# Making the mask on ScalarE, and the low part of the transposed context on VectorE

**Profiler page.** The page is one execution under the profiler, slowest core; times in us unless marked ns, Lnnn a source line. Parts: engine busy times, 40 slices in busy tenths (PEclk is TensorE's granted clock), DMA queues, the critical chain, the costliest instruction groups (busy, mean ns, idle before and its releaser), DMA issues. The chain is left out here.

```text
span 1461.7 us, 27031 instructions
## 1 busy us (share of the span) xinstructions
PE 1286.1 (88%) x8625; PEld 1184.3 (81%) x8625; DVE 1077.9 (74%) x2504; ACT 615.4 (42%) x1207; POOL 721.3 (49%) x739
## 2 busy tenths in 40 slices
PE   4899888798989889898997989899469999999997
PEld 4899788788878878887887888788359999999896
DVE  3687877877788787778778778877447777877684
ACT  3455454444544444443544445354113333333331
POOL 5546455554555655564555546553405434553252
PEclk7999999999999999999999999999679999999999
DMA  5876533345244334525333442523032123222300
GB/s 169 262 235 185 186 127 116 127 132 172 89 164 138 129 127 133 172 88 176 136 117 126 129 170 90 184 101 101 18 132 85 62 89 108 96 72 72 101 33 11
DMA packets 96664, 181.20 MB, mean 124 GB/s; under 512 B 8624, under 2 KB 76566, under 8 KB 96464
## 3 DMA queue, kind: packets, MB, share of 16 engines
q1 hardware_dynamic: 90448, 166.31, 34.6%
q0 software_dynamic: 6144, 14.09, 2.6%
HBM read 149.38 MB, written 33.82 MB: 125 GB/s over the span
## 5 line engine op out<-in xcount | busy, mean ns | idle before, releaser
L881 PE MATMUL outp<-ctx_hi,probsT_hi 128*128 128x256 f32 (+1 forms) x832 | 248.5, 299 | 0.0
L518 ACT ACTIVATE probsT_hi<-turn 128x512 fp32r<-128x512 f32 (+1 forms) x256 | 132.4, 517 | 263.1 <-PE turn L935 260.4
L882 PE MATMUL outp<-ctx_lo,probsT_hi 128*128 128x256 f32 (+1 forms) x832 | 236.9, 285 | 0.0
L883 PE MATMUL outp<-ctx_hi,probsT_lo 128*128 128x256 f32 (+1 forms) x832 | 236.7, 284 | 0.0
L935 PE MATMUL turn<-ident,probs 128*128 128x128 f32 (+1 forms) x832 | 144.9, 289 | 83.5 <-DVE probsT_lo L638 76.9
L881 PE MATMUL scores<-ctxT_hi,qkT_hi 128*128 128x402 f32 x512 | 205.8, 402 | 4.0 <-DVE rowmax L721 2.0
L935 PEld LDWEIGHTS turn<-ident,probs 128*128 128x128 f32 (+1 forms) x832 | 100.8, 146 | 115.3 <-DVE probsT_lo L638 97.7
L882 PE MATMUL scores<-ctxT_lo,qkT_hi 128*128 128x402 f32 x512 | 183.8, 359 | 0.0
L883 PE MATMUL scores<-ctxT_hi,qkT_lo 128*128 128x402 f32 x512 | 183.4, 358 | 0.0
L1196 ACT ACTIVATE hid_hi<-hid 128x512 fp32r<-128x512 f32 x128 | 81.0, 633 | 243.0 <-DVE hid L1244 243.0
L661 DVE TENSOR_SCALAR mask_add<-mask_in 128x1601 bf16<-128x1601 int32 x64 | 183.0, 2859 | 0.2
(11 more groups left out here) (159 smaller groups left out, 3287.3 us busy)
## 6 DMA issues: line engine op xcount, KB each, us to landing
mask_in<-in_mask_BxSxS_ik SPq DMA_DIRECT2D x64, 800.5 KB, 4.5
ctxT_lo_raw<-in_ctx_1024T SPq DMA_DIRECT2D x32, 804.0 KB, 7.2
room<-in_L_ffn_w SPq DMA_DIRECT2D x16, 1024.0 KB, 5.8
ctx_lo_raw<-in_ctx SPq DMA_DIRECT2D x16, 896.0 KB, 7.8
ctx_lo_raw<-in_ctx SPq DMA_DIRECT2D x16, 640.0 KB
slots<-blank SPq DMA_DIRECT2D x8, 1040.0 KB, 10.2
rows<-slots SPq DMA_DIRECT2D x16, 520.0 KB, 3.5
room<-in_x SPq DMA_DIRECT2D x16, 512.0 KB, 5.1
```

What stands on the lines that cost most here:

```text
L518: a.activation(out, in_, kw.pop("func", ACT.Copy), **kw).then_inc(S["turn_evac"], 1)
L881: mm(out, w_hi, m_hi, start=first, stop=False)
L882: mm(out, w_hi, m_lo, start=False, stop=False)
L883: return mm(out, w_lo, m_hi, start=False, stop=last)
```

**Starting point.**

- median of three runs: 1463.17 us
- the profiled execution: 1463.5 us, span 1461.7 us
- mean granted TensorE clock: 0.956
- TensorE busy: 1286.1 us, 88%
- VectorE busy: 1077.9 us, 74%
- GpSimd busy: 721.3 us, 49%
- ScalarE busy: 615.4 us, 42%
- DMA: 181.20 MB, mean 124 GB/s

**Task.**

```python
Q = layernorm(x) @ Wq + bq
K = ctx @ Wk + bk
V = ctx @ Wv + bv
scores = einsum('bik,bjk->bij', Q, K) / 16
scores = where(mask == 0, -inf, scores)        # mask: (16, 512, 1601) int32
context = einsum('bij,bjk->bik', softmax(scores), V)
x = x + layernorm(context) * gamma + beta
# then: router logits, argmax over 8 experts, two matmuls per expert, x = x + out
```

**Change tried.** The mask operation goes from VectorE to ScalarE. It is done a step earlier: in step `t`, right behind the exponential of tile `t`, ScalarE makes the mask of tile `t + 1`, as relu(1e30 - 1e30 x mask), which the score reduction now subtracts. The scaling by 1/16 moves from the exponential into the reduction, and the two one-column operations behind the reduction become one. GpSimd no longer makes `ctxT_lo`; VectorE does, at the end of its steps with `r` 0 and 1, in one instruction of 1608 elements each. GpSimd keeps `ctx_lo`, now with one instruction for a half where there were three or four (and the 65 remaining rows).

```diff
@@ GpSimd
             def low_part(at, par, r):
-                if r < KT:
-                    pool.wait_ge(S["ctxT_hi_done"], at.count(lambda t: KT * (t // QT + 1) + r + 1))
-                    for c in range(NC):
-                        sl = slice(c * CW, c * CW + CW)
-                        last = g.tensor_tensor(out=ctxT_lo[par][:, r, sl], in0=ctxT_raw[par][:, r, sl],
-                                               in1=ctxT_hi[par][:, r, sl].bitcast(F32), op=ALU.subtract)
-                    last.then_inc(S["ctxT_lo_done"], 1)
-                else:
+                if r >= KT:
                     j0, j1 = HALVES[r - KT]
                     full = min(j1, JF)
                     pool.wait_ge(S["ctx_hi_done"], at.count(lambda t: 2 * (t // QT + 1) + r - KT + 1))
-                    for j in range(j0, full, 2):
-                        js = slice(j, min(j + 2, full))
-                        last = g.tensor_tensor(out=ctx_lo[par][:, js, :], in0=ctx_raw[par][:, js, :],
-                                               in1=ctx_hi[par][:, js, :].bitcast(F32), op=ALU.subtract)
+                    last = g.tensor_tensor(out=ctx_lo[par][:, j0:full, :], in0=ctx_raw[par][:, j0:full, :],
+                                           in1=ctx_hi[par][:, j0:full, :].bitcast(F32), op=ALU.subtract)
@@ ScalarE
+            def mask_prep(at):
+
+                act.wait_ge(S["mask_in"], at.count(lambda t: 16 * (t + 2)))
+                a.activation(mask_neg[:, 0:SK], mask_in[:].bitcast(U32), ACT.Relu, bias=masked[:], scale=-MASKED) \
+                    .then_inc(S["mask_ready"], 1)
...
-                    a.activation(probs[:], probs[:], ACT.Exp, bias=negmax[:, t % 2:t % 2 + 1], scale=SCALE,
+                    a.activation(probs[:], probs[:], ACT.Exp, bias=negmax[:, t % 2:t % 2 + 1],
                                  accum_out=rowsum[:, t % 2:t % 2 + 1]).then_inc(S["exp_done"], 1)
+                if tile_ok(t + 1):
+                    mask_prep(at)
@@ VectorE
-            def mask_prep(at):
-
-                dve.wait_ge(S["mask_in"], at.count(lambda t: 16 * (t + 1)))
-                TS(mask_add[:, 0:SK], mask_in[:], 0.0, MASKED, ALU.is_equal, ALU.mult) \
-                    .then_inc(S["mask_ready"], 1)
+            def ctxT_low(at, par, k):
+
+                dve.wait_ge(S["ctxT_hi_done"], at.count(lambda t: KT * (t // QT + 1) + k + 1))
+                TT(out=ctxT_lo[par][:, k, :], in0=ctxT_raw[par][:, k, :],
+                   in1=ctxT_hi[par][:, k, :].bitcast(F32), op=ALU.subtract).then_inc(S["ctxT_lo_done"], 1)
...
-                if tile_ok(t):
-                    mask_prep(at)
                 if tile_ok(t - 1):
                     probs_low(at, 0)
...
                     v.tensor_tensor_reduce(out=probs[:].rearrange("p (c w) -> p c w", c=NC), in0=scores[:, :, 0:CW],
-                                           in1=mask_add[:].rearrange("p (c w) -> p c w", c=NC), scale=1.0,
-                                           scalar=-3e38, op0=ALU.add, op1=ALU.max,
+                                           in1=mask_neg[:].rearrange("p (c w) -> p c w", c=NC), scale=SCALE,
+                                           scalar=-3e38, op0=ALU.subtract, op1=ALU.max,
...
-                    STT(out=fullmax[:, o:o + 1], in0=rowmax[:, o:o + 1], scalar=SCALE, in1=kb,
-                        op0=ALU.mult, op1=ALU.add).then_inc(S["max_full"], 1)
-                    dve.wait_ge(S["max_full"], at.count(lambda t: t + 1))
-                    TT(out=negmax[:, o:o + 1], in0=kb, in1=fullmax[:, o:o + 1], op=ALU.subtract) \
-                        .then_inc(S["max_neg"], 1)
+                    STT(out=negmax[:, o:o + 1], in0=rowmax[:, o:o + 1], scalar=kb, in1=kb,
+                        op0=ALU.add, op1=ALU.subtract, reverse1=True).then_inc(S["max_neg"], 1)
...
+                if batch_ok(b + 1) and r < KT:
+                    ctxT_low(at, (b + 1) % 2, r)
```

More of the change, by code:

```diff
@@ L48 @@
 EPS = 1e-5
-MASKED = -1e30
+MASKED = 1e30
 NOWHERE = 65536.0
@@ L227, in attention @@
         mask_in = sb("mask_in", [P, SK], I32)
-        mask_add = sb("mask_add", [P, SKP], BF16)
+        mask_neg = sb("mask_neg", [P, SKP], BF16)
+        masked = sb("masked", [P, 1])
         probs = sb("probs", [P, SKP])
@@ L236, in attention @@
         rowmax = sb("rowmax", [P, 2])
-        fullmax = sb("fullmax", [P, 2])
         negmax = sb("negmax", [P, 2])
@@ L290, in attention @@
                      "x_in ctxT_in0 ctxT_in1 ctx_in0 ctx_in1 mask_in xres_in0 xres_in1 xres_in2 xres_in3 "
-                     "scores_full mask_ready max_raw max_full max_neg exp_done sum_inv "
+                     "scores_full mask_ready max_raw max_neg exp_done sum_inv "
                      "out_full attn_ready ctxT_hi_done ctxT_lo_done ctx_hi_done ctx_lo_done xres_beta "
@@ L298, in attention @@
             S[name] = sem(name)
-        MET = (S["consts"], 9)
+        MET = (S["consts"], 10)
         store_done = [S["store0"], S["store1"]]
@@ L416, in _ @@
             g.memset(halves[:], -0.5).then_inc(S["consts"], 1)
-            g.memset(mask_add[:, SK:SKP], MASKED).then_inc(S["consts"], 1)
+            g.memset(mask_neg[:, SK:SKP], MASKED).then_inc(S["consts"], 1)
+            g.memset(masked[:], MASKED).then_inc(S["consts"], 1)
             g.iota(rank[:], pattern=[[0, QT], [-1, EXPERTS]], base=EXPERTS, channel_multiplier=0,
@@ L421, in _ @@
                    allow_small_or_imprecise_dtypes=True).then_inc(S["consts"], 1)
-            pool.wait_ge(S["consts"], 7)
+            pool.wait_ge(S["consts"], 8)
             g.affine_select(out=ident[:], in_=ident[:], compare_op=ALU.not_equal, fill=1.0, base=0,
@@ L546, in _ @@
             a.activation(wv_hi[:], wv[:], ACT.Copy).then_inc(S["wv_hi_set"], 1)
+            act.wait_ge(S["consts"], 10)
+            def mask_prep(at):
+                act.wait_ge(S["mask_in"], at.count(lambda t: 16 * (t + 2)))
+                a.activation(mask_neg[:, 0:SK], mask_in[:].bitcast(U32), ACT.Relu, bias=masked[:], scale=-MASKED) \
+                    .then_inc(S["mask_ready"], 1)
             def step(at):
@@ L614, in _ @@
             TT, TS, STT = v.tensor_tensor, v.tensor_scalar, v.scalar_tensor_tensor
-            dve.wait_ge(S["consts"], 9)
+            dve.wait_ge(S["consts"], 10)
             dve.wait_ge(S["blank_set"], 3)
@@ L883, in three @@
                 return mm(out, w_lo, m_hi, start=False, stop=last)
-            pe.wait_ge(S["consts"], 9)
+            pe.wait_ge(S["consts"], 10)
             pe.wait_ge(S["wqk_in"], 64)
```

**After the run.** The kernel now needs 4.2% less time.

The kernel after the change takes 1405.01 us in the median of four runs (1403.82 to 1405.87), beside 1466.51 us for the kernel before in four: ratio 0.958 (0.954 to 0.961). The forecast was 1416 us, in a range from 1385 to 1448. The profiled execution has a span of 1402.0 us, 59.7 less than the 1461.7 of before, where the prediction's sum had 47 less.

What follows compares the result with a forecast made beforehand. TensorE was held back mainly in quarter 1, by VectorE's mask shut out while GpSimd subtracts. Thirteen batches fall from 64.0 to 59.7 us (56 less), undisturbed parts lose 9, net 47 off 1463: 1416 us, range 1385 to 1448.

Steps and rivals of the forecast that it cites:

- The stall of quarter 1: A batch's second step: VectorE's mask waits behind four GpSimd subtractions; the next low half of probabilities starts 5 us late.
- A clean step: A step near the end with none of next batch's work: grows by 0.88 us, from 12.19 to 13.07.
- The wait for `xn2T`: TensorE waiting for ScalarE's `xn2T` evacuation ahead of the router logits: about 0.9 us in quarters 0, 1 and 3.
- `ctxT_lo` on VectorE: End of quarters 0 and 1: one VectorE subtraction of 1608 elements, 1.81 us, without waiting for GpSimd.
- Rival 2: The exclusion moves with the work: VectorE's new subtractions and GpSimd wait, up to 4 us per batch; 18%.
- rivals 3 and 4: 3: ScalarE table switches each step, 1580 us, 5%; 4: mask arrives late, 1 us more per step, 1480 us, 4%.
- the residual row waits until 4.9 and is done at 5.4: Quarter 0, a batch's first step: VectorE's row waits for GpSimd's pieces and last 65 rows; us from step's start.
- a load 1.3 us late: Transposed context's load lands 14.3 us after quarter 0's start; attention output ready 2.5 us into quarter 1.
- Quarter 2: A batch's third step: TensorE's 15.5 us of work plus 1.4 of waits, 16.9 us.
- Quarters 0 and 3: A batch's first and last steps: 13.6 us (before 13.5) and 13.9 us (before 14.1).
- The ledger of the span: Thirteen batches 56 us less; batch 1 +4.1, batch 0 +3.5, last three steps +2.6, start wins about 1; net 47.
- Rival 1: TensorE runs freely, not held up by `xn2T` and the attention output: 1354 us; chance 10%.

Runs made afterwards that it cites:

- e9: Kernel before with only the mask moved, made a step early at the end of VectorE's step; GpSimd keeps `ctxT_lo`: 1350.76 us, ratio 0.922.
- e5: Kernel after with ScalarE's mask operation cut to 8 columns from tile 2 on: 1361.23 us, ratio 0.924.
- e6: Kernel after with ScalarE's mask moved behind the evacuation of `xn2T` instead of ahead of it: 1413.64 us, ratio 0.964.
- e8: Kernel after with ScalarE's mask cut in three, behind the first three probability evacuations of the step using it; mask load at SyncE's step end: 1348.66 us.
- e11: e8 with `ctxT_lo` made by GpSimd again in its four pieces: 1343.89 us, ratio 0.919.
- e1: Kernel after with `ctxT_lo` back on GpSimd in four pieces of 402 columns: 1435.5 us, ratio 0.975.
- e3: Kernel after with GpSimd's `ctx_lo` in pieces of 512 columns again instead of one joined instruction: 1408.98 us, ratio 0.957.

**Why the prediction was right, and where it missed.**

- **What bounds the kernel.** The stall of quarter 1 was rightly put down to the mask waiting behind GpSimd's four pieces. e9 shows it by moving the mask alone.
- **The mask on ScalarE: 1.63 us forecast, 1.62 measured. A clean step: 13.07 forecast, 13.11 measured.** The wait for `xn2T` was forecast at 0.9 us, and is 1.05 in the mean of 40, in the three quarters that were named (0.9 in quarter 1, 1.1 and 1.2 in quarters 0 and 3). e5 shows what the mask costs there in all, 3.0 us per batch; e6 shows that the price isn't the place within ScalarE's tail. For the choice of engine, the Trainium skill ("ScalarE: Activation LUTs", Rules for kernel authors) sends relu and multiplications to VectorE; the trace agrees for the operation, 0.99 us in e9 against 1.62. For the kernel the place decides and not the engine: 1350.76 us late on VectorE (e9), 1348.66 in ScalarE's gaps (e8), 1405.01 in ScalarE's tail.
- **`ctxT_lo` on VectorE: 1.81 us and no wait forecast, 1.83 in the median (one of 32 took 2.86, in the start, and one 2.43, in batch 1).** Rival 2 didn't come about: but for these two, the subtraction wasn't held up by GpSimd. GpSimd's scatter did (below), and none of TensorE's waits in 200 to 960 us is put down to GpSimd. Nor did rivals 3 and 4: there is one table load in all, and no wait for the mask's load among ScalarE's in that stretch.
- **The step that failed is quarter 0, "the residual row waits until 4.9 and is done at 5.4".** It was done at 4.6 in the mean. The 65 rows behind the joined subtraction, which I had put ahead of it, came after it in nine of thirteen batches, and the joined subtraction was 0.3 us shorter than I had it. With it fell the next one, quarter 1: a load 1.3 us late. The context's load landed 13.2 us into quarter 0 in the mean, not 14.3, and ScalarE waited for it 0.6 us in 200 to 960 us all told. The attention output is ready 1.2 us into quarter 1, not 2.5, and quarter 1 takes 14.5 us where the sum had 15.3.
- **Quarter 2 was 0.5 us too long in the sum (16.9, measured 16.4).** TensorE idles 0.9 us in it (16.38 - 15.47), not 1.4. **Quarters 0 and 3 were too short** by 0.6 and 0.3 us. For quarter 0 the sum had no term for the granted clock: without the five at 0.89 it is 13.5 to 13.7, as forecast. Together the four miss by 0.5 us per batch, which hides single misses of up to 0.8: that the time of a batch came so close is luck in part.
- **The ledger of the span.** Forecast against measured: 52 steps between tiles 9 and 61, -56 and -62.7; batch 1, +4.1 and +3.3; batch 0 with the start, +2.5 and +1.9; the last three steps, +2.6 and -2.1. In the last three, two steps grow by 0.9 and 1.0, as forecast, but from the start of the last one to the first expert transposes it is 59.3 us (952.44 to 1011.7) instead of 63.4 (1007.36 to 1070.7). The step was no clean one before, as the sum had taken it: in it the mask waited for GpSimd's low part of the first expert's weights and took 3.85 us, 2.9 more than undisturbed; where the rest of the 4.1 us went is open. VectorE, then GpSimd, in the kernel before:

```profile
1010.25 3.85 DVE L661 TENSOR_SCALAR mask_add<-mask_in 128x1601 bf16<-128x1601 int32 x1
```

```profile
1008.65 4.58 POOL L501 TENSOR_TENSOR ctxT_lo<-room,ctxT_hi 128x2048 fp32r<-128x2048 f32 x1
```

- The 6.7 us of the first entry are the batches at 59.2 instead of 59.7 (13 x 0.5 = 6.5). Two entries that the sum didn't have cancel: the step of tile 8, 13.01 to 13.69, and the expert part behind its first transposes, 0.7 less.
- **Rival 1, TensorE free at 1354 us,** didn't come about with this change, for the reason given against it. Its price was sound: e8, e9 and e11 reach it (1349, 1351, 1344) with other places for the same work.
- **Slips in the working that don't move the sum.** 12.6 us of mask per batch is four medians; the mean of the 64 (2859 ns) gives 11.4. The attention output at 16.2 is 2.6 us into quarter 1, not 2.5. Halfway to rival 1 is 1385, as the range has it, not 1390.

What stays open: which of two engines gets its turn between back-to-back GpSimd instructions (e1 and e3 differ), why the granted clock fell in some quarters 0 and not in others (TensorE had waited 1.2 us just before the step in both kinds), and what the merged one-column operation is worth. No run took these alone.

**What to carry to other kernels.**

When an operation varies from 1 to 5 us with the same shape, find what runs beside it before giving it to another engine: moving it within its own queue, away from its neighbour, was worth 113 us here (e9); the whole change, with the move to an engine on the critical loop, is worth 54 to 61. Work that must be added to an in-order engine goes where that engine waits for another, if need be in pieces (e8), and not behind the operation that sets the pace. Test the halves of a change apart, and each again with the other's best version: the second half here gained 4.0 us per batch, 2.3 or nothing, or lost 0.7, depending on where the mask stood.

**What the runs showed of the hardware.**

GpSimd's scatter (an indirect DMA that GpSimd issues itself) was shut out by VectorE's subtraction with two SBUF inputs. I had taken it for free of that, since it only writes descriptors. In the kernel after, VectorE and GpSimd:

```profile
336.82 1.83 DVE L662 TENSOR_TENSOR ctxT_lo<-ctxT_lo_raw,ctxT_hi 128x1608 fp32r<-128x1608 f32 x1 [1.57 <-ACT ctxT_hi L516]
```

```profile
337.04 2.54 POOL L480 DMA_INDIRECT slots<-row,slot  x1 [0.18 <-issue]
339.88 1.00 POOL L480 DMA_INDIRECT slots<-row,slot  x1 [0.31 <-issue]
```

The first scatter ends 0.93 us after the subtraction, nearly its own length of 1.0. Thirteen of the 64 scatters of this kernel last over 1.3 us, up to 2.56, where the kernel before has none over 1.38. All thirteen began within a subtraction and ended 0.84 to 0.93 us after it (one 1.07); those that had begun ahead of the subtraction, or within 0.03 us of its start, kept their 1.04. e8, where no scatter overlaps a subtraction, has none over 1.26. The Trainium skill ("SBUF — State Buffer", Who interferes with whom) calls the shared pair of ports an exclusive lock which the one who comes first holds for the whole instruction. The scatters' ends agree with that for VectorE's side. For GpSimd's side the trace agrees in e1, where the row ends 0.3 us after the last piece, but there the lock passed from one piece to the next three times with VectorE waiting.
